# Two conditioned transformer blocks on eight cores: second norm's modulation at the start, layer 1's gate rows in its attention

## The chip, the cores and the metric

The kernel is one program for one Trainium2 chip, run on 8 of its cores at once. The cores don't talk to each other: each takes one token tile of 128 tokens out of one batch and computes everything that this tile needs. The metric is the device time in microseconds of the slowest core.

## What is computed

Two transformer blocks over x of shape (2, 512, 144), with a condition c of shape (2, 144). D is 144, there are 16 heads of 9 features, and the hidden size is 576. Cut to what matters:

```python
mod = silu(c) @ ada_w + ada_b                       # both layers
sh_msa, sc_msa, g_msa, sh_mlp, sc_mlp, g_mlp = split(mod, 6)
h = layer_norm(x) * (1 + sc_msa) + sh_msa
x = x + g_msa * attention(h)                        # softmax, 16 heads, output projection
h = layer_norm(x) * (1 + sc_mlp) + sh_mlp
x = x + g_mlp * (gelu(h @ fc1 + b1) @ fc2 + b2)     # layer 0
# layer 1: the last step is a mixture of 4 experts, top 2 by h @ w_gate
x = x + g_mlp * sum_e(cw[e] * (gelu(h @ w1[e] + b1[e]) @ w2[e] + b2[e]))
```

There are four norms, numbered 0 to 3 in the kernel: attention and feed-forward of layer 0, attention and experts of layer 1. Each has a shift and a scale that come out of c (the columns), and each block has two gates that also come out of c (the gate rows 0 to 3: attention and feed-forward of layer 0, attention and experts of layer 1).

## The kernel before

**Staging.** A core loads all 512 tokens of its batch as four tiles of 128. Layer 0 is computed for all four tiles, layer 1's keys and values for all four, and layer 1's queries, projection and experts only for the core's own tile (tile 0). Tiles are taken in two halves of two (u = 0 and 1).

**Order.** All is written out by hand, engine by engine, with semaphores between them; each engine runs its list in order. SyncE issues nearly all transfers at the start, in the order of the list (L227 to L250). Lines that matter:

- *Columns and modulation.* `columns(n)` (L632) is four VectorE multiply-and-sum instructions (L640) over the weights `ada_m` and `ada_r` of norm n with silu(c); `modulation(n)` (L643) makes scale and shift per feature of them (L647, L648, L650). Norm 0 is taken at the start (L692, L694); norm 1 at L726, after the last reduced queries of layer 0's attention and ahead of `modulated_parts(1, 0)` (L728), which applies scale and shift to the transposed tail features (L617, L618) and splits them in bf16 parts (L626 to L630). All weights of norms 1 to 3 come with two transfers (L239, L240).
- *Gate rows.* `gate_row(n)` (L876) is two fp32 matmuls on TensorE (L886, L887) that spread gate n over 128 rows of a PSUM bank; `gate_out(n)` copies it on ScalarE to `gates`, and GpSimd multiplies weights by it (L301): the output projection by gate 0 and 2 (`gate_proj`), the second feed-forward weights by gate 1, the experts' by gate 3. Rows 0 and 1 are taken in layer 0's attention, rows 2 and 3 in layer 0's feed-forward (L1195, L1198), in bank 1.
- *Layer 0's feed-forward.* Up: `up_main_features` (L1149) and `up_tail_features` (L1151); then gelu on ScalarE; then `down` (L1169, L1171) per tile; then on VectorE the residual (L681), the sums of the next norm (L569, L573, L578), on GpSimd `rstd` (L262), on VectorE `z` (L593) and the parts (L607), on TensorE their transposes (L841, L843, L848).
- *Attention.* Per pair of heads: scores for the maxima (`for_max`, L976, preceded by a number of warming matmuls whose result is unused, L833), the maxima on VectorE (L661), queries reduced by the maximum (POOL L286, L288; TensorE L1030; copy), scores again (L994), exponential on ScalarE (L459), outputs (L1048). After the last pair of a tile: copy `oS`, transposes L1060, reciprocal (L674), `o_tok`, transposes L1074, `oT`, projection L1079 and L1082.

Of the kernel before, what the change touches and what calls it, by code (L numbers as in the profile page):

```python
# [70 lines left out]
KEYS0_BANK = (6, 7, 7, 6)  # L71
KEYS1_BANK = ((0, 3), (1, 6))
V0_BANK = (4, 5)
GATE_BANK, GATE_COL = (6, 6, 1, 1), (0, D, 0, D)
LAST_BANK = 1
PROJ_BANK = ((6, 7, 6, 6), (7,))
UP_BANK = (4, 5, 0)
# [29 lines left out]
def two_blocks(nc, x, consts, ada_main, ada_tail, ada_gates, wqkv, w_tails, w_parts, wo, wo_tails, w1, w2, b2, out):  # L107
    ctx = ExitStack()
    with ctx:
# [73 lines left out]
        ps = ctx.enter_context(nc.psum_tensor("ps", [P, 8, 512], fp32))  # L183
        psb = [ps[:, n, :].bitcast(bf16) for n in range(8)]

        NAMES = """x_in0 x_in1 consts_in ada0_in ada1_in adag_in wq_in wq1_in wt0_in wt1_in wf_in wt2_in w1_in w2_in
        wo_in we_in w2e_in out_done
        ones_p cols_0 z_pad vs_pad qk_pad ones_o ones_h w_split h_split half_set table id_b silu_a one_v warm_v cb_tr cb_v cols_v mod_v gate_mm
        sp_q0 k00_ev gates_a gated qkv_mm v_mm qk_ev v_ev heads_tr oT_ev last_ev proj_mm x_new
# [35 lines left out]
        @block.sync  # L225
        def _(sp):
            sp.dma_start(X[:, 0:TU, :], x[:, 0:TU, :]).then_inc(s["x_in0"], 16)  # L227
            sp.dma_start(X[:, TU:T, :], x[:, TU:T, :]).then_inc(s["x_in1"], 16)
            sp.dma_start(ada_m[:, 0, :, :], ada_main[:, 0, :, :]).then_inc(s["ada0_in"], 16)
            sp.dma_start(ada_r[0:TAIL_ROWS[0], 0, :, :], ada_tail[0:TAIL_ROWS[0], 0, :, :]).then_inc(s["ada0_in"], 16)  # L230
            sp.dma_start(wq_m[:, 0, :], wqkv[0]).then_inc(s["wq_in"], 16)
            for r in (0, RG):
                sp.dma_start(w_tail[r:r + RG, 0:3 * D], w_tails[:, 0:3 * D]).then_inc(s["wt0_in"], 16)
            sp.dma_start(ada_g[:, :], ada_gates[0:P, :]).then_inc(s["adag_in"], 16)
            sp.dma_start(ada_gt[:, :], ada_gates[P:D + 1, :]).then_inc(s["adag_in"], 16)
            sp.dma_start(w_rest[:, 0:W_GATE], w_parts[:, 0:W_GATE]).then_inc(s["wf_in"], 16)
            sp.dma_start(wo_m[:, :, :], wo.rearrange("l p f -> p l f")).then_inc(s["wo_in"], 16)
            sp.dma_start(wo_t[:, :, :], wo_tails.rearrange("l p f -> p l f")).then_inc(s["wo_in"], 16)
            sp.dma_start(ada_m[:, 1:, :, :], ada_main[:, 1:, :, :]).then_inc(s["ada1_in"], 16)  # L239
            sp.dma_start(ada_r[:, 1:, :, :], ada_tail[:, 1:, :, :]).then_inc(s["ada1_in"], 16)  # L240
            for r in (0, RG):
                sp.dma_start(w_tail[r:r + RG, 3 * D:], w_tails[:, 3 * D:]).then_inc(s["wt1_in"], 16)
            sp.dma_start(wq_m[:, 1, :], wqkv[1]).then_inc(s["wq1_in"], 16)
            sp.dma_start(w1_m[:, 0:HID], w1[:, 0:HID]).then_inc(s["w1_in"], 16)
            sp.dma_start(w2_0[:, 0:NM0 - 1, :], w2[0:(NM0 - 1) * P, :].rearrange("(m p) d -> p m d", p=P)).then_inc(s["w2_in"], 16)
            sp.dma_start(w2_0[0:R0 + 1, NM0 - 1, :], w2[(NM0 - 1) * P:HID + 1, :]).then_inc(s["w2_in"], 16)
            sp.dma_start(w_rest[:, W_GATE:], w_parts[:, W_GATE:]).then_inc(s["wt2_in"], 16)
            sp.dma_start(w2_1[:, :, :], w2[HID + 1:, :].rearrange("(m p) d -> p m d", p=P)).then_inc(s["w2e_in"], 16)
            sp.dma_start(b2_row[:, :, :].rearrange("p e d -> p (e d)"), b2.partition_broadcast(P)).then_inc(s["w2e_in"], 16)
            sp.dma_start(w1_m[:, HID:], w1[:, HID:]).then_inc(s["we_in"], 16)  # L250

            sp.wait_ge(s["acc_v"], 2 * E)
            sp.dma_start(out, acc[:, :]).then_inc(s["out_done"], 16)
            sp.wait_ge(s["out_done"], 16)

        @block.gpsimd
        def _(pool):
# [45 lines left out]
            def gate_proj(l):  # L303
                pool.wait_ge(s["gates_a"], 2 * l + 1)
                gate(wo_m[:, l, :], gates[0:GD, 2 * l, :])
                gate(wo_t[:, l, :], gates[0:GL, 2 * l, :])
# [63 lines left out]
            split_experts(6)  # L370
            split_experts(7)
            rstd_of(1, 1)
            gate_proj(1)
            for u in range(U):
                rstd_of(2, u)
            pool.wait_ge(s["qk_ev"], 2 * T)
            split(pool, a[1]["spp"], 0, 1, slice(TU, T), slice(NH // 2, NH), sp_p)
            for n in range(NHG):
                max_parts(1, n)
            pool.wait_ge(s["w2e_in"], 32)  # L380
            pool.wait_ge(s["gates_a"], 4)
            for m in range(2):
                gate(b2_row[:, 2 * m:2 * m + 2, :], gates[:, 3:4, :].broadcast_to([P, 2, D]))
            for m in range(0, NM1, 2):
# [8 lines left out]
        def _(act):  # L393
# [133 lines left out]
                act.activation(hm0_last[0:R0, u, :], ps[0:R0, UP_BANK[2], 0:SU], ACT.Gelu).then_inc(s["gelu"], 1)  # L527

            gelu_out(0)
            gate_out(2)  # L530
            modulate(1, 1)
            gate_out(3)
            gelu_out(1)
            preload(ACT.Exp, 4)
            modulate(2, 0)
# [11 lines left out]
                values_out(1, t)  # L547
            keys_half_out(0, 1)
            keys_half_out(1, 1)
            less_out(0)  # L550
            for k in range(NU[1]):
                exponential(1, k)
# [10 lines left out]
        def _(v):  # L563
# [67 lines left out]

            def columns(n):  # L632

                v.wait_ge(s["ada1_in" if n else "ada0_in"], 32)
                v.wait_ge(s["cols_0"], 1)
                for k in range(2):
                    r = TAIL_ROWS[n] if k else P
                    for m in range(2):
                        col = (ada_r if k else ada_m)[0:r, n, m, :]
                        v.scalar_tensor_tensor(col, col, 1.0, silu_row[0:r, :], ALU.mult, ALU.mult,  # L640
                                               accum_out=cols[0:r, n, k, m:m + 1]).then_inc(s["cols_v"], 1)
# [52 lines left out]
            modulation(0)  # L694
            tails(0, 0)
            tails(0, 1)

            q = a[0]
            v.wait_ge(s["qk_pad"], 2)
# [23 lines left out]
            normalise_parts(1, 0)  # L723
            outputs(0, 2, 3, pv_bank(0, 2 * NHG))
            less_out(0, NGRP[0] - 1)
            columns(1)  # L726
            modulation(1)
            modulated_parts(1, 0)  # L728
            tail_parts(1, 0)
            residual(2, "proj_mm", 3, PROJ_BANK[0][2])  # L730
# [96 lines left out]
        def _(pe):  # L827
# [48 lines left out]
            def gate_row(n):  # L876

                pe.wait_ge(s["cb_v"], 2)
                pe.wait_ge(s["adag_in"], 32)
                if n == 0:  # L880
                    pe.wait_ge(s["k00_ev"], 1)
                    pe.wait_ge(a[0]["k0_ev"], 1)
                elif n == 1:
                    pe.wait_ge(s["gates_a"], 1)
                to, cs = ps[:, GATE_BANK[n], GATE_COL[n]:GATE_COL[n] + D], slice(n * D, (n + 1) * D)
                mm(to, cb_m[:, :], ada_g[:, cs], start=True, stop=False, skip_group_check=True)  # L886
                mm(to, cb_t[:, :], ada_gt[:, cs], start=False, stop=True, skip_group_check=True).then_inc(s["gate_mm"], 1)  # L887
# [110 lines left out]
            def less_queries(l, g):  # L998
# [25 lines left out]
                                pe.wait_ge(q["q_ev"], 6)  # L1024
                elif g == 0:
                    pe.wait_ge(q["q_ev"], 2)
                else:
                    pe.wait_ge(q["qm_ev"], g)
                for pp in range(2):
# [162 lines left out]
            pe.wait_ge(s["gated"], GATED_W2)  # L1192
            for t in tiles_of(1, 0):
                down(t)
            gate_row(2)  # L1195
            transpose_z(1, 1)
            pe.wait_ge(s["gates_a"], 3)
            gate_row(3)  # L1198
            pe.wait_ge(ln[1]["h"], 2)
            up_main_features(1, range(NM0 - 1))  # L1200
            pe.wait_ge(s["h_split"], 6)
            up_main_features(1, range(NM0 - 1, NM0))
            up_tail_features(1)
            pe.wait_ge(s["gates_a"], 4)
            down(TU)
            transpose_z(2, 0)
            down(TU + 1)
# [19 lines left out]
            keys_half(1, 1)  # L1227
            for i in range(NU[1] + LAG):
                if i < NU[1]:
                    for_max(1, i, 2 if i <= LAG else 1)  # L1230
                if i >= LAG + 3:
                    group_outputs(1, *divmod(i - LAG - 3, 2))
                if i >= LAG:
                    less_max(1, i - LAG)
                if i % 2 and 0 <= (i - 3) // 2 < NGRP[1]:
                    less_queries(1, (i - 3) // 2)
# [128 lines left out]
```

## Time and profile before

| | us |
|---|---|
| median of three runs | 148.74 (148.35 to 149.56) |
| the profiled execution | 149.97 |
| its span on the slowest core (core 4) | 148.2 |
| its spans on the eight cores | 145.7 to 148.2 |
| busy on core 4: TensorE, VectorE, ScalarE, GpSimd | 127.9, 102.6, 77.4, 71.4 |

A row of the profile names the engine (PE is TensorE, PEld its weight loads, DVE VectorE, ACT ScalarE, POOL GpSimd, SP SyncE), the line of the kernel, the operation, and what is written from what. Times are microseconds from the start of the span. The idle time of an engine ahead of an instruction stands in brackets, with the instruction that ended it.

### The profile page before, as it was taken

How to read it: one execution, taken by the hardware profiler on the slowest of the kernel's cores; microseconds unless marked ns; L12 is line 12 of the kernel's file. 1: busy time of each engine (PE TensorE's matmuls, PEld its weight loads, DVE VectorE, ACT ScalarE, POOL GpSimd, SP SyncE). 2: the span in 40 equal slices, each digit the busy share in tenths (PEclk: the TensorE clock that was granted, in tenths of full speed). 3: DMA queues.
4: the chain of work that ended last, by engine and by line, in shares of the span. 5: the costliest groups of instructions: out<-in, count | busy, mean ns of one | idle time of the engine just before them, and what ended most of it. 6: DMA issues, size and time to landing. Idle time of an engine off the chain costs nothing.

```text
span 148.2 us, 4554 instructions; the slowest of 8 cores (145.7 to 148.2 us)
## 1 busy us (share of the span) xinstructions
PE 127.9 (86%) x1541; PEld 78.8 (53%) x1547; DVE 102.6 (69%) x248; ACT 77.4 (52%) x116; POOL 71.4 (48%) x160
## 2 busy tenths in 40 slices
PE   5879988789999888888999999897987797688993
PEld 1245645445555554445567486744742355337982
DVE  0573878688899777878978288458439959535651
ACT  4513563778895766566777411821571578501510
POOL 7412676778877777776473022110501249910200
PEclk9999999999999999999999999996589999999999
DMA  3867999439800000000000000000000000000000
GB/s 77 181 198 202 242 226 186 125 111 98 322 7 4 4 0 7 0 2 4 0 4 4 0 0 0 9 0 0 0 0 0 4 0 4 0 0 0 7 0 20
DMA packets 5592, 7.59 MB, mean 51 GB/s; under 512 B 349, under 2 KB 4608, under 8 KB 5341
## 3 DMA queue, kind: packets, MB, share of 16 engines
q1 hardware_dynamic: 5427, 7.16, 20.6%
q8 instruction: 13, 0.21, 0.6%
q10 hardware_dynamic: 144, 0.15, 0.3%
q14 instruction: 8, 0.07, 0.2%
HBM read 7.24 MB, written 0.07 MB: 49 GB/s over the span
## 4 chain that ended last, share of the span: by engine, by line
PE 40%; POOL 21%; DVE 15%; issue 14%; ACT 3%; DMA 3%; POOLq 1%; DVEq 1%; ACTq 0%
POOL wR L269 5%; PE ps L1048 4%; DVE mx L661 4%; PE ps L1281 4%; POOL wR L271 4%; POOL w_rest L271 4%; PE ps L1169 3%; PE ps L1251 3%; PE ps L994 3%; DMA X<-in_x 3%; PE ps L976 2%; PE ps L858 2%; PE ps L1149 2%; PE ps L833 2%; PE ps L934 2%
## 5 line engine op out<-in xcount | busy, mean ns | idle before, releaser
L661 DVE TENSOR_REDUCE mx<-ps 128x2 f32<-128x1024 f32 x40 | 48.0, 1222 | 6.7 <-PE ps L976 6.1
L459 ACT ACTIVATE prob<-ps 128x1024 f32<-128x1024 f32 x40 | 40.3, 1024 | 11.1 <-PE ps L994 10.1
L1048 PE MATMUL ps<-prob,vS 128*32 128x128 f32 x640 | 25.4, 278 | 0.7 <-ACT prob L459 0.7
L833 PE MATMUL ps<-warm 128*128 128x512 bf16 x58 | 18.6, 430 | 3.4 <-DVE warm L683 1.6
L1048 PEld LDWEIGHTS ps<-prob,vS 128*32 128x32 f32 x640 | 15.2, 109 | 8.4 <-issue 7.0
L994 PE MATMUL ps<-qmT,kT 56*128 56x128 bf16 x320 | 16.5, 218 | 1.6 <-DVE qmT L666 0.8
L976 PE MATMUL ps<-kT,qT 54*128 54x512 bf16 x80 | 15.8, 383 | 1.6 <-ACT prob L459 1.1
L262 POOL TENSOR_TENSOR rstd<-ve,minus_half 128x2 f32<-128x2 f32 (+1 forms) x7 | 4.9, 697 | 20.4 <-DVE ve L578 20.4
L994 PEld LDWEIGHTS ps<-qmT,kT 56*128 56x128 bf16 x320 | 9.7, 94 | 8.8 <-issue 8.3
L286 POOL CAST qk<-mx 128x4 bf16<-128x4 f32 x20 | 4.0, 200 | 16.7 <-DVE mx L661 14.8
L833 PEld LDWEIGHTS ps<-warm 128*128 128x128 bf16 x64 | 6.1, 106 | 9.9 <-issue 7.4
L269 POOL TENSOR_SCALAR wR<-w_rest,cst 102x288 bf16<-102x288 f32 (+1 forms) x20 | 10.3, 516 | 1.9 <-POOL w_rest L271 1.7
L212 POOL CAST qk<-qk 128x432 bf16<-128x432 f32 (+2 forms) x8 | 4.0, 505 | 12.0 <-ACT qk L401 11.8
L301 POOL TENSOR_TENSOR w<-w,gates 128x288 f32<-128x288 f32 (+1 forms) x12 | 9.1, 789 | 0.0
L1030 PE MATMUL ps<-idb,qk 128*128 128x128 bf16 x40 | 5.6, 221 | 3.6 <-POOL qk L288 3.4
L401 ACT ACTIVATE qT<-ps 128x512 bf16<-128x512 bf16 (+1 forms) x8 | 5.6, 703 | 5.6 <-PE ps L907 3.2
L666 DVE COPY qmT<-ps 128x256 bf16<-128x256 bf16 x19 | 5.4, 285 | 4.4 <-PE ps L1030 4.4
L401 ACT ACTIVATE kT<-ps 128x1024 bf16<-128x1024 bf16 (+1 forms) x7 | 6.8, 967 | 3.3 <-PE ps L927 3.0
L407 ACT ACTIVATE hT<-ps,ab_b,ab_a 128x256 f32<-128x256 f32 (+1 forms) x7 | 3.7, 547 | 9.0 <-PE ps L841 5.2
L271 POOL TENSOR_TENSOR wR<-w_rest,wR 102x288 bf16<-102x288 f32 (+1 forms) x10 | 7.4, 744 | 1.5
L271 POOL TENSOR_TENSOR w_rest<-w_rest,wR 102x288 f32<-102x288 f32 (+1 forms) x10 | 7.3, 734 | 1.5
L976 PEld LDWEIGHTS ps<-kT,qT 54*128 54x128 bf16 x80 | 4.2, 93 | 7.0 <-issue 5.9
(148 smaller groups left out, 221.2 us busy)
## 6 DMA issues: line engine op xcount, KB each, us to landing
w<-in_w SPq DMA_DIRECT2D x1, 1296.0 KB, 20.9
w_m<-in_w SPq DMA_DIRECT2D x1, 1152.0 KB, 9.4
w_rest<-in_w_parts SPq DMA_DIRECT2D x1, 919.6 KB
ada_m<-in_ada_main SPq DMA_DIRECT2D x1, 435.0 KB
wq_m<-in_wqkv SPq DMA_DIRECT2D x2, 216.0 KB, 7.0
ada_r<-in_ada_tail SPq DMA_DIRECT2D x1, 346.6 KB
X<-in_x SPq DMA_DIRECT2D x2, 144.0 KB, 3.9
ada_g<-in_ada_gates SPq DMA_DIRECT2D x1, 288.0 KB
```

Source lines behind the costliest of these rows:

```text
L269: pool.tensor_scalar(part, rest, less[0:RP, 2 + n:3 + n], 1.0, ALU.mult, ALU.mult).then_inc(s["w_split"], 1)
L271: pool.tensor_tensor(part if n else rest, rest, part, ALU.subtract).then_inc(s["w_split"], 1)
L301: pool.tensor_tensor(to, to, by, ALU.mult).then_inc(s["gated"], 1)
L401: act.activation(out_, in_, ACT.Copy).then_inc(sem_, 1)
L459: act.activation(prob[:, g % PROBS, 2 * pp:2 * pp + 2, :, :], ps[:, b:b + 2, :].rearrange("p b (c q) -> p b c q", c=T), ACT.Exp, scale=1.0 ...
L661: v.reduce_max(mx[:, j % 2, 2 * n:2 * n + 2], ps[:, b:b + 2, :], AX.X, negate=True).then_inc(q["mx"], 1)
L833: mm(ps[:, bank, :], warm[:, 0:P], warm[:, :], start=True, stop=True)
L976: last = mm(ps[:, b + hh, :], qT[rows, j % 2, n, :], kT[rows, n, :], start=True, stop=True)
L994: last = mm(ps[:, b + hh, c * P:(c + 1) * P], kT[rows, k % NPAIR, c * P:(c + 1) * P], qmT[rows, g % 2, pp, :], start=True, stop=True)
L1030: last = pe.transpose(psb[other_bank(l, 2 * g + 3)][:, pp * P:(pp + 1) * P], qk[:, 0, j, 4 * m + 2 * pp:4 * m + 2 * pp + 2, :], idb[:, :])
L1048: last = mm(ps[RG * h:RG * (h + 1), bank, x * P:(x + 1) * P], vS[:, c, x, h, y * RG:(y + 1) * RG], prob[:, g % PROBS, h, c, :], start=(y = ...
L1281: last = mm(to, hm1[r0:r1, m * P:(m + 1) * P], w2_1[r0:r1, m, :], start=(lo == e * HID), stop=(lo + r1 - r0 == hi))
```

## The change

It has two parts. In the first, the columns and the modulation of norm 1 are computed right after the tails of norm 0, while VectorE would wait for the first copied queries and keys. For that the transfer of the columns' weights is divided: norm 1's weights are loaded with two transfers right behind layer 0's tail weights, those of norms 2 and 3 with two in the old place, under a semaphore of their own.

In the second, gate rows 2 and 3 are taken in layer 1's attention, after the maxima scores of units 1 and 2, in bank 7 instead of bank 1. One ScalarE copy takes both out, the first reduced queries of layer 1 (which also use bank 7) wait for it, and GpSimd gates layer 1's output projection after the reduced maxima of layer 1 instead of before norm 2's rstd. The numbers of warming matmuls ahead of the eight maxima scores go from 2, 2, 2, 2, 2, 1, 1, 1 to 2, 1, 0, 0, 1, 1, 1, 1. The core of the diff:

```diff
-GATE_BANK, GATE_COL = (6, 6, 1, 1), (0, D, 0, D)
+GATE_BANK, GATE_COL = (6, 6, 7, 7), (0, D, 0, D)
...
                 sp.dma_start(w_tail[r:r + RG, 0:3 * D], w_tails[:, 0:3 * D]).then_inc(s["wt0_in"], 16)
+            sp.dma_start(ada_m[:, 1, :, :], ada_main[:, 1, :, :]).then_inc(s["ada1_in"], 16)
+            sp.dma_start(ada_r[:, 1, :, :], ada_tail[:, 1, :, :]).then_inc(s["ada1_in"], 16)
...
-            sp.dma_start(ada_m[:, 1:, :, :], ada_main[:, 1:, :, :]).then_inc(s["ada1_in"], 16)
-            sp.dma_start(ada_r[:, 1:, :, :], ada_tail[:, 1:, :, :]).then_inc(s["ada1_in"], 16)
+            sp.dma_start(ada_m[:, 2:, :, :], ada_main[:, 2:, :, :]).then_inc(s["ada2_in"], 16)
+            sp.dma_start(ada_r[:, 2:, :, :], ada_tail[:, 2:, :, :]).then_inc(s["ada2_in"], 16)
...
             rstd_of(1, 1)
-            gate_proj(1)
...
             for n in range(NHG):
                 max_parts(1, n)
+            gate_proj(1)
             pool.wait_ge(s["w2e_in"], 32)
-            pool.wait_ge(s["gates_a"], 4)
...
             gelu_out(0)
-            gate_out(2)
             modulate(1, 1)
-            gate_out(3)
             gelu_out(1)
...
             keys_half_out(1, 1)
+            act.wait_ge(s["gate_mm"], 4)
+            copy(gates[:, 2:4, :], ps[:, GATE_BANK[2], 0:2 * D].rearrange("p (n d) -> p n d", n=2), s["gates_a"])
             less_out(0)
...
             tails(0, 1)
+            columns(1)
+            modulation(1)
...
             less_out(0, NGRP[0] - 1)
-            columns(1)
-            modulation(1)
             modulated_parts(1, 0)
...
                     pe.wait_ge(s["gates_a"], 1)
+                elif n == 2:
+                    pe.wait_ge(a[1]["q_ev"], 2)
...
                 elif g == 0:
                     pe.wait_ge(q["q_ev"], 2)
+                    pe.wait_ge(s["gates_a"], 3)
...
-            gate_row(2)
             transpose_z(1, 1)
-            pe.wait_ge(s["gates_a"], 3)
-            gate_row(3)
...
-            pe.wait_ge(s["gates_a"], 4)
             down(TU)
...
-                    for_max(1, i, 2 if i <= LAG else 1)
+                    for_max(1, i, (2, 1, 0, 0, 1, 1, 1, 1)[i])
+                if i in (1, 2):
+                    gate_row(1 + i)
```

## Rows read from the trace of the kernel before

**Rows 1.** All cores: span and mean granted TensorE clock.

```profile
core 4: 148.2 us, clock 0.977
core 5: 145.7 us, clock 1.000
```

**Rows 2.** Windows: stretch, length, busy by engine, granted clock, DMA; core 0, then 4.

```profile
102.00:105.00 3.00, 2.56 (x30) 1.53 (x28) 2.79 (x8) 1.88 (x4) 1.59 (x4) 1.00 0.00 0
...
102.00:105.00 3.00, 3.00 (x14) 1.49 (x13) 1.60 (x5) 0.47 (x2) 0.00 (x0) 0.50 0.00 0
```

**Rows 3.** Chain of waits, core 4: start, length, engine, tile, line.

```profile
13.50 0.41 ACT qk L401
...
74.83 0.59 DVE ada_m L640 x4
...
76.95 0.73 DVE ab_b L650
...
89.00 0.48 PE ps L886 x2
89.49 0.44 PE ps L887 x2
...
113.91 1.22 DVE mx L661
...
115.20 0.83 DVE mx L661
```

**Rows 4.** Rows in order of time, VectorE at the start: start, length, instruction.

```profile
8.76 0.30 DVE L640 SCALAR_TENSOR_TENSOR ada_m<-ada_m,silu_row 128x145 f32<-128x145 f32 x1
...
10.19 0.16 DVE L650 TENSOR_TENSOR ab_b<-ab_p,cols 128x2 f32<-128x2 f32 x1
...
10.53 1.13 DVE L601 TENSOR_SCALAR hR<-ps,ab_a,ab_b 64x256 f32<-64x256 f32 x2 [0.18 <-DVE ab_b L650]
...
14.00 0.40 DVE L212 CAST qk<-qk 128x144 bf16<-128x144 f32 x1 [2.35 <-ACT qk L401]
```

**Rows 5.** SyncE's issue, then transfers with median us from issue to landing.

```profile
3.63 0.89 SPq L233 DMA_DIRECT2D w_tail<-in_w_tails  x2
...
w_tail<-in_w_tails SPq DMA_DIRECT2D x2, 54.0 KB, 4.7
...
wq_m<-in_wqkv SPq DMA_DIRECT2D x1, 216.0 KB, 8.7
```

**Rows 6.** Rows in order of time, end of layer 0's attention, TensorE and VectorE.

```profile
76.10 0.38 PE L848 MATMUL ps<-cst,z 128*102 128x128 f32 x2
...
80.75 0.38 PE L1060 MATMUL ps<-cst,oS 128*128 128x128 f32 x2
...
81.33 0.26 DVE L674 RECIPROCAL rc<-ps 128x16 f32<-128x16 f32 x1
```

**Rows 7.** Rows in order of time, layer 0's feed-forward and first norm of layer 1.

```profile
87.80 0.56 DVE L607 TENSOR_SCALAR z<-X,mv,rstd 128x96 f32<-128x96 f32 x2
...
88.43 0.38 PE L848 MATMUL ps<-cst,z 128*102 128x128 f32 x2
...
94.23 0.62 DVE L593 TENSOR_SCALAR z<-X,mv,rstd 128x144 f32<-128x144 f32 x2 [0.94 <-POOL rstd L262]
...
95.15 0.27 PE L841 MATMUL ps<-cst,z 128*128 128x128 f32 x1
...
99.11 0.62 DVE L593 TENSOR_SCALAR z<-X,mv,rstd 128x144 f32<-128x144 f32 x2 [0.95 <-POOL rstd L262]
...
99.87 0.30 PE L841 MATMUL ps<-cst,z 128*128 128x128 f32 x1
```

**Rows 8.** Rows in order of time, layer 1's attention on TensorE; GpSimd's last rstd.

```profile
110.33 0.60 PE L833 MATMUL ps<-warm 128*128 128x512 bf16 x2
...
113.81 0.27 PE L1030 MATMUL ps<-idb,qk 128*128 128x128 bf16 x2 [0.84 <-POOL qk L288]
...
132.57 0.55 POOL L262 TENSOR_TENSOR rstd<-ve,minus_half 128x1 f32<-128x1 f32 x1 [2.93 <-DVE ve L578]
```

More of the change, by code:

```diff
@@ L184, in two_blocks @@
         psb = [ps[:, n, :].bitcast(bf16) for n in range(8)]
-        NAMES = """x_in0 x_in1 consts_in ada0_in ada1_in adag_in wq_in wq1_in wt0_in wt1_in wf_in wt2_in w1_in w2_in
+        NAMES = """x_in0 x_in1 consts_in ada0_in ada1_in ada2_in adag_in wq_in wq1_in wt0_in wt1_in wf_in wt2_in w1_in w2_in
         wo_in we_in w2e_in out_done
@@ L632, in columns @@
             def columns(n):
-                v.wait_ge(s["ada1_in" if n else "ada0_in"], 32)
+                v.wait_ge(s[("ada0_in", "ada1_in", "ada2_in", "ada2_in")[n]], 32)
                 v.wait_ge(s["cols_0"], 1)
```

## The prediction

> **What bounds the kernel now.** I read the view of all cores first [rows 1]. The profiled execution took 149.97 us: a span of 148.2 on its slowest core and 1.77 outside it. That core is 2.5 us longer than core 5. The windows say why [rows 2]: between 102 and 105 us core 4 had TensorE at 0.50, which is 1.2 of its two levels 1.2 and 2.4 GHz, while core 0 had 1.00. The stretches before 99 us look the same on all cores, so I read them on core 4 and keep in mind that a core without this fall would end near 146 + 1.8 = 147.8. The median of the three runs, 148.74, lies between the two; I take a saving found in the profiled execution off the median.
>
> Then the chain of waits, in order of time [rows 3]. The moved work is all on it: VectorE computes the columns from 74.83 and is done with the modulation at 76.95 + 0.72 = 77.67, so 2.84 us, and TensorE's last gate row takes 0.48 + 0.44 = 0.92 from 89.00. The reader is to see here that 2.84 + 0.92 and more stand on the chain, and then to distrust it: a chain names who came last, not how far behind the second was. So for each edit I look for the second one, in the time-ordered rows around it.
>
> **Part 1, columns and modulation of the second norm to the start: cost there.** The same instructions for the first norm (four sums, three small ones) run from 8.76 to 10.19 + 0.16 = 10.35, 1.59 us [rows 4], with GpSimd idle. In their new place they follow the two tails, which end at 10.53 + 1.13 = 11.66, and end at 13.25. VectorE waited 2.35 us there and its next instruction starts at 14.00, released by the first query and key copy. So they cost nothing, with 0.75 to spare, if their weights are in by 12.4. If that cover is gone, they push the splits on which the first keys wait, one for one.
>
> Their two transfers are now issued right behind the layer 0 tail weights, that is from about 4.52 to 5.5. The transfers issued at 3.63 to 4.52 landed 4.7 us after issue (median), and the layer 1 query weights, issued some 9 us later behind a far longer queue, took 8.7 [rows 5]. The new ones land between 5.0 + 4.7 = 9.7 and 5.0 + 8.7 = 13.7. The near end is that of the neighbour in the queue, so I take 9.7 to 10.5. The change also issues two transfers more and moves the gate weights, the feed-forward tail weights and the output weights two places back on SyncE's queue, about 0.9 us; the first of them to be used are the gate weights, between the maxima scores of the layer 0 attention, well behind 14.0, so nothing. What is left of the columns' weights goes in the old place.
>
> **Part 1, the gain.** Without its columns VectorE can take the normalised parts as soon as TensorE has transposed them, 76.10 + 0.38 = 76.48, so at about 76.6 and not 77.85: some 1.3 us earlier [rows 6]. All that it does there (four steps of the bf16 parts, a residual, a tile's sums) moves by 1.3 up to the reciprocal of the last tile at 81.33. That waits for a second thing: TensorE's transposes of the last outputs, which end at 80.75 + 0.38 = 81.13 and hang on the last exponentials, not on VectorE. So of 2.84 us on the chain 1.3 becomes a lead, and of the lead only 81.33 - 81.13 = 0.20 can be cashed, less the time that a semaphore takes. Bounds 0 and 0.20; I take 0.10. The rest turns into VectorE waiting before the reciprocal. The GpSimd splits beside it may become a little shorter; they are not last.
>
> **Part 2, gate rows out of the feed-forward.** TensorE sheds two gate rows, ScalarE two copies, GpSimd the gating of the output weights. Main features of the second half can start when ScalarE's hT is there, about 89.0, instead of 89.93. TensorE gains 0.9. But VectorE's line beside it gains nearly nothing: its parts end at 87.80 + 0.56 = 88.36. A transpose follows VectorE by 0.14 (99.11 + 0.62 = 99.73, then 99.87), so the second tail transpose could start at 88.50; the pair that began at 88.43 for 0.38 with 0.27 for one started it at 88.54: 0.04, call it 0.05 with bounds 0 and 0.05. From there the parts, two residuals, sums, rstd and the next z (94.23 + 0.62 = 94.85) are VectorE's and GpSimd's, unchanged in length. TensorE's transpose of the second z started at 95.15 behind its own work; it can start at 94.85 + 0.14 = 94.99 [rows 7]. So the 0.9 shrinks to 0.16, bounds 0.1 and 0.9, and TensorE waits for z instead. The second down tile, the last residual and the whole head of layer 1 hang on this and move by 0.10 + 0.05 + 0.16 = 0.31.
>
> **Part 2, gate rows into the attention.** Six warming matmuls go (2, 2, 2, 2, 2, 1, ... become 2, 1, 0, 0, 1, 1, ...) and two gate rows of at most 0.92 come. Two warming matmuls took 0.60, so one 0.3 [rows 8]. Walked in order from 110.33: maxima scores 1 at about 110.6 for 0.3, row 2 from 110.92 to 111.84, scores 2 at 111.84, row 3 from 112.16 to 113.08, scores 3 at 113.08 for 0.4. VectorE takes them at 113.91 [rows 3], so they are in time by 0.4. The new wait is at the first reduced queries (bank 7 is shared): ScalarE's copy of both rows starts about 113.2, takes 0.41 as the copy of 288 columns in [rows 3], and is seen at 113.8. The transposes stood at 113.81, waiting 0.84 for GpSimd. A dead heat: cost 0, bounds 0 and 0.3. Behind that wait stand scores 4 and the first exponential. ScalarE has nothing else to do there.
>
> Scores 4 have one warming matmul fewer ahead of them. VectorE's maxima start every 1.13 to 1.14 us, but the fifth came at 115.20 instead of 113.91 + 1.14 = 115.05, for want of those scores. 0.15 can be had; bounds 0 and 0.15, and with the dead heat I take 0.10. On GpSimd the output weights' gating (two, some 1 us) now stands before that of the expert weights, whose end moves from 129.6 to 130.6; the next that GpSimd owes is the last rstd at 132.57, before which it was idle for 2.93 (so the gating ended at 129.64), and the projection comes long after its weights. Nothing.
>
> **Sum.** 0.10 + 0.05 + 0.16 + 0.10 = 0.41 us. Profiled execution 149.97 - 0.41 = 149.56; median 148.74 - 0.41 = 148.33.
>
> **Rivals.** A: the chain is right as a price list. If the last outputs and z were not second so closely, VectorE's 1.3 and TensorE's 0.9 would both be cashed: 148.74 - 2.2 = 146.5. For it speaks that both stand on the chain of waits; against it rows 6 and 7. Chance 0.10.
>
> B, on the other side: the clock. Taking the gate rows away leaves TensorE with four short transposes between 87.5 and 89 and with a new wait before z near 94.5, all ahead of the gap around 100 us after which core 4 fell. If that makes some core fall in most executions, the profiled one is typical: 149.97 - 0.41 = 149.6; if it falls in the feed-forward too, at a further 2.5, 152. Core 4 is 2.5 us late with 3 us at the low level for certain and perhaps twice that; half to one us more of it eats the gain. Against it: seven of eight cores came through the gap at 1.00, and before 88.9 the gate rows were among dense matmuls. Chance 0.12. The Trainium skill (TensorE: Matmul & The Clock Gate, Part 4) says that transposes do not count as TensorE activity in the way matmuls do; by that rule what is left at 87.5 to 89 keeps nothing warm and B is the forecast, 149.6. The trace shows only that core 0 still had 1.00 behind the gap near 100 us.
>
> C: the columns' weights land at 13.7. The columns end at 15.3 instead of 14.0 and the head of the kernel is 1.3 late: 148.33 + 1.3 = 149.6. It costs from a landing after 12.4 on. Chance 0.08.
>
> D: the dead heat is lost. The first reduced queries come 0.3 to 0.9 late (0.9 if a gate row more than I count stands ahead of them): 148.6 to 149.2. Chance 0.10.
>
> The forecast holds the remaining 0.60, with 148.0 to 148.7.
>
> **How the numbers follow.** Predicted 148.3. The range of eight in ten takes in C, D and the milder B above, and part of the way to A: 147.3 to 149.8. About 1% (1.5 us) is what a measurement of this kernel can tell from no change. Faster by over 1% is A and a trace of spread, 0.11; slower by over 1% (above 150.2) the harder half of B and a little spread, 0.08; the same 0.81.
>
> **What would show it.** Right: the new columns near 11.6 to 13.2 with no wait before them and the first split at 14.0; VectorE idle for about 1 us before the reciprocal near 81.2, released by TensorE's transposes; main features at 89.0; TensorE idle before the transposes at 94.9, released by VectorE's z; the fifth maximum 1.14 after the fourth. Wrong: the first split later than 14.1; the first reduced queries released by ScalarE and late; a granted clock at 0.50 on several cores before 100 us; or a reciprocal a full microsecond earlier, which would be A.

## The result and the profile after

The changed kernel took 155.23 us in the median (154.75 to 156.1, 4 runs) beside 149.15 for the kernel before on the same chip: a ratio of 1.042 [1.034, 1.049]. It is 6 us slower; 148.3 was predicted, with 149.8 as the upper end. The profiled execution took 156.1. Here and below a time is the median of all runs of a kernel, while a ratio (with its 95% interval in brackets) leaves out executions that were markedly slower than the same kernel's best.

All cores of the changed kernel, beside [rows 1]:

```profile
core 2: 154.2 us, clock 0.953
core 5: 151.1 us, clock 0.977
core 7: 151.4 us, clock 0.955
```

No core is near the 145.7 of [rows 1], and none has kept the full clock. So two things are to be found: some 5 us on the core that lost least, and a clock that fell on all eight. The chain of waits of core 2, the core with the longest span, gives the place at once:

```profile
122.37 0.23 PE ps L1034 x2
122.90 7.90 DVE ada_m L641 x4
130.81 0.47 DVE ada_r L641 x4
...
135.62 4.31 PE ps L834 x10
```

L641 is the column sum, and these are the columns of the fourth norm (number 3), which the change did not touch. Nothing in the prediction speaks of them. VectorE of core 5 in order of time, behind the last fused queries:

```profile
119.63 0.29 DVE L667 COPY qmT<-ps 128x256 bf16<-128x256 bf16 x1 [1.94 <-PE ps L1034]
119.84 7.67 DVE L641 SCALAR_TENSOR_TENSOR ada_m<-ada_m,silu_row 128x145 f32<-128x145 f32 x1
...
127.44 0.30 DVE L641 SCALAR_TENSOR_TENSOR ada_m<-ada_m,silu_row 128x145 f32<-128x145 f32 x1
...
128.75 0.26 DVE L675 RECIPROCAL rc<-ps 128x16 f32<-128x16 f32 x1
```

and GpSimd of the same core:

```profile
118.12 0.49 POOL L303 TENSOR_TENSOR wo_m<-wo_m,gates 108x144 f32<-108x144 f32 x1
118.57 0.48 POOL L303 TENSOR_TENSOR wo_t<-wo_t,gates 37x144 f32<-37x144 f32 x1
119.02 1.54 POOL L303 TENSOR_TENSOR b_row<-b_row,gates 128x288 f32<-128x288 f32 x2
120.52 6.82 POOL L303 TENSOR_TENSOR w<-w,gates 128x288 f32<-128x288 f32 x9
```

One sum takes 7.67 us and the next, of the same shape, 0.30. It ends 0.17 us after GpSimd's stream of products does (120.52 + 6.82 = 127.34). It is so on all eight cores: 5.85 to 7.67 us, the longer the earlier the sum meets the stream. VectorE of core 5 in the kernel before, which the prediction did not show:

```profile
119.98 0.29 DVE L666 COPY qmT<-ps 128x256 bf16<-128x256 bf16 x1 [1.94 <-PE ps L1030]
120.19 0.77 DVE L640 SCALAR_TENSOR_TENSOR ada_m<-ada_m,silu_row 128x145 f32<-128x145 f32 x1
...
120.90 0.90 DVE L640 SCALAR_TENSOR_TENSOR ada_m<-ada_m,silu_row 128x145 f32<-128x145 f32 x1
...
125.47 0.26 DVE L674 RECIPROCAL rc<-ps 128x16 f32<-128x16 f32 x1 [0.60 <-PE ps L1060]
```

and its GpSimd:

```profile
118.48 1.56 POOL L301 TENSOR_TENSOR b_row<-b_row,gates 128x288 f32<-128x288 f32 x2
119.99 7.10 POOL L301 TENSOR_TENSOR w<-w,gates 128x288 f32<-128x288 f32 x9
```

There the same sums lie beside the same products and take 0.77 to 0.90, about one for each product. That too is almost three times the 0.30 of the start in [rows 4], where GpSimd was idle: the conflict was in the old trace, in a mild form. In the changed kernel the reciprocal comes at 128.75 and not 125.47, and TensorE waits for it:

```profile
129.68 0.43 PE L1078 MATMUL ps<-cst,o_tok 128*108 128x128 f32 x1 [4.02 <-DVE o_tok L677]
```

In this wait the clock falls. Windows of core 5: stretch, length, busy by engine, granted clock, DMA:

```profile
124.00:128.00 4.00, 1.06 (x5) 0.46 (x5) 4.00 (x7) 1.87 (x3) 3.34 (x5) 1.00 0.00 0
128.00:132.00 4.00, 2.32 (x7) 1.18 (x7) 1.53 (x8) 0.00 (x0) 0.00 (x0) 0.70 0.00 0
132.00:136.00 4.00, 4.00 (x10) 1.52 (x11) 1.54 (x6) 0.00 (x0) 0.55 (x1) 0.50 0.00 0
```

Every core had 0.50 (1.2 GHz) for some of the time from 128 to 139. Four (0, 1, 4, 7) had it for some of the time from 110 to 123 too, ahead of TensorE's wait, and two (2, 6) from 44 to 51. Core 0:

```profile
108.00:112.00 4.00, 3.53 (x18) 1.71 (x17) 4.00 (x4) 0.63 (x2) 0.42 (x2) 0.91 0.00 0
112.00:116.00 4.00, 4.00 (x27) 1.53 (x26) 3.17 (x4) 2.21 (x3) 0.62 (x3) 0.50 0.00 0
```

### The profile page after: what moved, and what is told of

Same layout as the page of the kernel before. It is cut to its first block, busy times and chain, and to the rows that moved or that the text cites. A ratio compares the mean times of both kernels' runs of the same rounds, so it can differ in the third digit from the quotient of the medians.

```text
span 154.2 us, 4541 instructions; the slowest of 8 cores (151.1 to 154.2 us)
## 1 busy us (share of the span) xinstructions
PE 130.1 (84%) x1535; PEld 79.0 (51%) x1541; DVE 107.2 (70%) x248; ACT 77.4 (50%) x115; POOL 70.5 (46%) x160
## 4 chain that ended last, share of the span: by engine, by line
PE 52%; DVE 24%; issue 13%; ACT 4%; POOL 2%; DMA 2%; DVEq 1%; ACTq 0%; POOLq 0%
PE ps L1052 11%; PE ps L997 6%; DVE ada_m L641 6%; DVE mx L662 5%; PE ps L979 5%; PE ps L834 4%; PE ps L1283 3%; PE ps L1253 3%; ACT prob L460 3%; PE ps L1034 2%; DMA X<-in_x 2%; PE ps L1153 2%; PE ps L859 2%; PE ps L1086 2%; PE ps L1083 2%
## 5 line engine op out<-in xcount | busy, mean ns | idle before, releaser
L1052 PE MATMUL ps<-prob,vS 128*32 128x128 f32 x640 | 26.5, 287 | 0.7 <-ACT prob L460 0.7
L834 PE MATMUL ps<-warm 128*128 128x512 bf16 x52 | 19.5, 493 | 3.4 <-DVE warm L684 1.6
L1052 PEld LDWEIGHTS ps<-prob,vS 128*32 128x32 f32 x640 | 15.9, 112 | 9.2 <-issue 7.7
L997 PE MATMUL ps<-qmT,kT 56*128 56x128 bf16 x320 | 17.0, 223 | 1.9 <-DVE qmT L667 1.3
L979 PE MATMUL ps<-kT,qT 54*128 54x512 bf16 x80 | 16.5, 400 | 1.9 <-ACT prob L460 1.5
L641 DVE SCALAR_TENSOR_TENSOR ada_m<-ada_m,silu_row 128x145 f32<-128x145 f32 x8 | 9.5, 1225 | 0.1
```

The costliest lines, as they stand in the source:

```text
L834: mm(ps[:, bank, :], warm[:, 0:P], warm[:, :], start=True, stop=True)
L979: last = mm(ps[:, b + hh, :], qT[rows, j % 2, n, :], kT[rows, n, :], start=True, stop=True)
L997: last = mm(ps[:, b + hh, c * P:(c + 1) * P], kT[rows, k % NPAIR, c * P:(c + 1) * P], qmT[rows, g % 2, pp, :], start=True, stop=True)
L1052: last = mm(ps[RG * h:RG * (h + 1), bank, x * P:(x + 1) * P], vS[:, c, x, h, y * RG:(y + 1) * RG], prob[:, g % PROBS, h, c, :], start=(y = ...
```

## The experiments

Three questions: what holds the sum, what the held sum costs, and why the clock falls ahead of it. "Low cores" below are the cores per execution whose mean granted clock is under 0.995; the kernel before had 0.7 to 1.5 of them in the four sets of runs (medians 148.9, 149.1, 148.1, 148.2). "Clean cores" are those at 0.997 or more; their mean span tells the time without falls of the clock, 145.8 for the kernel before. Where few cores stayed clean this mean is rough: nine in a_pool_early and in a_rotate, eleven in a_warm20 and in a_one_gap. To "take turns" is what the sums do in the kernel before: each gets its place beside one product. A sum is "held" when it ends only with the stream.

**Which part of the change.** GpSimd's order alone, on the kernel before (b_pool_move):

```diff
             rstd_of(1, 1)
-            gate_proj(1)
...
                 max_parts(1, n)
+            gate_proj(1)
             pool.wait_ge(s["w2e_in"], 32)
```

> The kernel before with one edit: GpSimd gates layer 1's output projection after the four reduced maxima of layer 1, right ahead of the bias and expert gating, as in the changed kernel. Gate rows, columns and warming matmuls stay as before. Theory S (stall): in the changed kernel the first column sum of norm 3 took 7.67 us on core 5, to the end of GpSimd's gating, where it took 0.77 before; the 1 us by which the gating stream moved is enough to do that. Then here too the first sum takes over 5 us, the projection comes 3.5 to 4.5 us later, the granted clock falls after it, and the time is 153 to 156. Rival W (work on TensorE): the loss comes from the gate rows in the attention or from their absence in the feed-forward; then this kernel stays at 149, within 1%.

154.47 us, 1.038 [1.030, 1.046]; the first sum took 7.66 to 7.68 on all cores. Moving two small products on GpSimd gives nearly the whole loss, 5.6 of 6.1 us. Part 1 alone (b_part1: the transfers, columns(1) and modulation(1) as in the changed kernel):

> The kernel before with part 1 alone: norm 1's columns and modulation at the start, their weights loaded there. Theory S: the start and layer 0 are as forecast, 0.1 us gained, and norm 3's sums meet GpSimd as before (0.8 to 0.9 us each): 149.0, between 148.3 and 149.7. Rival P (part 1 takes part in the loss, by its transfers or by a shift of VectorE against GpSimd): 152 or more.

149.43, 1.004 [0.999, 1.008]; sums of 0.76 to 0.90, clean cores 145.83. No gain or cost shows. It had 2.5 low cores per execution beside 1.5 of the kernel before; whether that is more than chance these runs don't tell. Two ways to keep the rest of the change but part sums and products: the products ahead of the last two maxima (a_pool_early), or the columns of norm 3 where those of norm 2 stood, and these one place earlier still (a_rotate):

```diff
             for n in range(NHG):
+                if n == 2:
+                    gate_proj(1)
                 max_parts(1, n)
-            gate_proj(1)
```

> The changed kernel with one edit: GpSimd gates layer 1's output projection ahead of the third reduced maxima, in a wait of 1.7 us, so that its bias and expert gating starts where it did before. Theory S: norm 3's sums take 0.8 to 0.9 us each again, the clock stays at 1.00 on most cores, and what is left is the forecast's saving of 0.4: 148.2 to 149.0. Rival W: the loss stays, 154 or more. Rival between: the stall hangs on a phase of tenths of a microsecond and strikes some cores, 150 to 154.

> The changed kernel with columns and modulation of norms 2 and 3 each moved one place earlier: norm 2's where norm 1's stood before (end of layer 0's attention, 2.8 us beside GpSimd's splits), norm 3's where norm 2's stood (feed-forward, under the wait for rstd, 1.0 us). No sum is left beside the gating stream, which stays where the change put it. Theory S: no stall, clock at 1.00, 147.8 to 148.8; the last reciprocal of layer 0's attention is again led by VectorE. Rival W: 154 or more.

For a_rotate the edit was:

```diff
             less_out(0, NGRP[0] - 1)
+            columns(2)
+            modulation(2)
             modulated_parts(1, 0)
...
-            columns(2)
+            columns(3)
...
-            modulation(2)
+            modulation(3)
...
             less_out(1, NGRP[1] - 1)
-            columns(3)
-            modulation(3)
```

151.17, 1.017 [1.008, 1.027], and 150.78, 1.016 [1.006, 1.025]. The stall is gone in both, as expected, but the times lie above my ranges (149.0 and 148.8 at most): 1.6% stays. Clean cores took 145.83 and 145.47, so what stays is not in them: there were 5.8 low cores per execution in each. The 145.47 is the one place where a part of the forecast saving (0.3 us) shows in a span.

**The clock.** The kernel before with only the warming counts of the changed one (b_warm8):

```diff
-                    for_max(1, i, 2 if i <= LAG else 1)
+                    for_max(1, i, (2, 1, 0, 0, 1, 1, 1, 1)[i])
```

> The kernel before with only the warming counts of the changed kernel's layer-1 rounds (2, 1, 0, 0, 1, 1, 1, 1 instead of 2, 2, 2, 2, 2, 1, 1, 1); gate rows, columns and GpSimd's order as before, so no stall of a column sum. Theory W (with fewer warming matmuls the granted clock falls in layer 1's attention on more cores): several cores per execution below 1.000, with falls between 108 and 122 us, and 150 to 151 us. Theory P (the falls come from part 1 of the change, or from chance): clocks as in the kernel before (one or two low cores per execution), and the same time within 1%, 148.5 to 149.5.

151.28, 1.018 [1.013, 1.023], 8.0 low cores: theory W. In its profile all eight cores fall between 110 and 115 and stay low to between 120 and 125; two of them, 3 and 4, had 0.50 from 100 to 107 as well, as core 4 of [rows 2]. Core 0 of it:

```profile
108.00:112.00 4.00, 1.84 (x11) 0.50 (x8) 4.00 (x4) 0.38 (x1) 0.42 (x2) 0.83 0.00 0
112.00:116.00 4.00, 4.00 (x34) 1.78 (x32) 3.00 (x5) 2.05 (x2) 0.83 (x4) 0.50 0.00 0
```

and core 0 of the kernel before:

```profile
108.00:112.00 4.00, 3.16 (x17) 0.79 (x16) 3.56 (x4) 0.04 (x1) 0.42 (x2) 1.00 0.00 0
112.00:116.00 4.00, 3.08 (x33) 1.38 (x34) 3.86 (x5) 2.43 (x3) 0.68 (x4) 1.00 0.00 0
```

In these rounds TensorE waits for VectorE's maxima, and the warming matmuls are what it does meanwhile: 3.16 us of 4 against 1.84. Busy time alone doesn't decide it, though: core 0 of the changed kernel was busy for 3.53 us in that stretch and fell (above), core 0 of a_rotate for 3.50 and kept 1.00. What the runs show is how often a core falls with which counts. Then the rotated version with all warming matmuls back (a_rotate_w) or most of them (a_rotate_mid):

```diff
-                    for_max(1, i, (2, 1, 0, 0, 1, 1, 1, 1)[i])
+                    for_max(1, i, (2, 1, 1, 2, 2, 1, 1, 1)[i])
```

> The changed kernel with rotated columns (those of norm 2 after the queries of layer 0, those of norm 3 in norm 2's place) and the warming counts of before (2, 2, 2, 2, 2, 1, 1, 1), with the gate rows still in layer 1's attention. Theory W: the falls at 110 to 122 us are gone; the time comes to 148.3 to 149.3, with the cores that keep the full clock at 145.5 to 146. Theory P: falls as in the rotated version without the warming matmuls (5.8 low cores per execution), 150.5 to 151. If the gate rows lengthen the rounds the fast cores are at 146 or more.

> The changed kernel with rotated columns and warming counts of 2, 1, 1, 2, 2, 1, 1, 1 in layer 1's rounds (10 before the last three as 2, 1, 0, 0, 1 had 4, and 2, 2, 2, 2, 2 had 10, this has 8). Theory W: falls of the clock between 108 and 122 us are rare, one to three low cores per execution, with the cores at full clock between 145.5 (fewest) and 146.3 (all warming matmuls): 148.3 to 149.5 us. Rival: the two matmuls of a gate row don't replace warming ones and falls stay at five or six low cores per execution, 150.5.

149.87, 1.005 [1.001, 1.009], with 2.1 low cores and clean ones at 146.32 (above the 149.3 that I gave); and 149.08, 1.001 [0.998, 1.005], with 1.5 and 145.86. In neither profile did a core fall from 108 to 122. So two gate rows don't stand in for six warming matmuls but about do for two, and with all of them back the clean cores take 0.5 us longer. The rest of the pieces: the changed kernel without part 1 and without the stall (a_part2_early), and part 1 with the rotation, gate rows and warming as before (b_rotate):

> The changed kernel without part 1 (columns of norm 1 back before layer 0's attention output) and with the gate products on GpSimd ahead of its last two maxima, so that nothing stalls: what is left are the gate rows and the warming counts in layer 1's attention. Theory W: low clocks from 110 to 122 us only, none of the falls at 44 to 51 us, 150 to 151. Theory P (part 1 makes the falls at 44 to 51): clocks as before, 148.8 to 149.5.

> The kernel before with part 1 of the change and the rotation of the other columns (norm 2's behind the last fused query of layer 0, norm 3's in norm 2's place, none at the end); gate rows left in the feed-forward, warming as before. Stall theory: no sum stands beside GpSimd's gating of the output weights, so that the four sums of 0.77 to 0.90 us are gone from the end and the reciprocal of norm 3 comes no earlier than TensorE's transposes let it; 0.3 to 0.5 us less on cores at the full clock, 145.3 to 145.6. Theory W: clocks as before, 148.2 to 148.8. Theory P: low clocks on most cores, 150 to 151.

150.86, 1.017 [1.008, 1.026], with 5.0 low cores, two of eight falling at 112 (my theory W held) and two at 44 to 51 (which it excluded, and which therefore come without part 1 too); and 148.97, 1.000 [0.996, 1.004]. Taking the slow sums from the end brought nothing, against my 0.3 to 0.5 us: clean cores 145.78. The sums had been hidden behind TensorE's transposes, for which the reciprocal waited 0.60 in the kernel before.

**What holds the sum.** Each of GpSimd's products on w made to wait for the one before (a_gaps), and norm 3's sums with their second input read from PSUM (a_psum_in; its columns of norm 3 are then not those of the reference, and only its times count):

```diff
+                pool.wait_ge(s["gated"], GATED_B2 + m // 2)
                 gate(w2_1[:, m:m + 2, :], gates[:, 3:4, :].broadcast_to([P, 2, D]))
```

```diff
-  v.scalar_tensor_tensor(col, col, 1.0, silu_row[0:r, :], ALU.mult, ALU.mult,
+  v.scalar_tensor_tensor(col, col, 1.0, ps[0:r, 7, 0:D + 1] if n == 3 else silu_row[0:r, :], ALU.mult, ALU.mult,
```

> The changed kernel in which each of GpSimd's eight products on w waits for the end of the one before it, so that its stream has a gap between two products (before, they are issued back to back). Theory S (the first column sum of norm 3 finds no turn while GpSimd's products follow each other without a gap): the sum comes through in a gap, at most 0.9 us each in place of 7.67, the reciprocal of norm 3 comes about where it came before, and the time falls by 3 to 4 us to 151 to 152, as in the version with the products ahead of the maxima (151.2). Rival R (what holds the sum is the load of the shared memory whatever the gaps, or the sum waits for the end of the whole stream by a semaphore): the sum still takes 6 to 8 us, and the time stays at 155.

> The changed kernel with the second input of norm 3's four column sums read from PSUM (bank 7) in place of silu_row in SBUF; the columns of norm 3 are then not those of the reference, and all else is as in the changed kernel. Theory T (VectorE's operation is held since it reads two inputs from SBUF, beside GpSimd's products): the sums take about 0.3 to 0.4 us each and do not stall, and the time falls to 151 to 152. Rival R (any operation of VectorE on SBUF is held beside the stream): 6 to 8 us for the first of them as before, 155 us.

a_gaps (nine products wait, where the expectation says eight): 151.86, 1.028 [1.018, 1.037], no sum over 0.95 us, so a gap in the stream lets a sum through. With 5.5 low cores per execution it is no faster than the other versions without the stall. a_psum_in: 155.00, as slow as the changed kernel, so its time goes against my expectation; its rows say why. VectorE, core 5:

```profile
122.15 0.29 DVE L641 SCALAR_TENSOR_TENSOR ada_m<-ada_m,ps 128x145 f32<-128x145 f32 x1
...
122.82 0.30 DVE L641 SCALAR_TENSOR_TENSOR ada_r<-ada_r,ps 102x145 f32<-102x145 f32 x1
...
123.23 6.47 DVE L648 SCALAR_TENSOR_TENSOR ab_a<-cols,cst 128x2 f32<-128x2 f32 x1
```

GpSimd's products ran from 121.36 to 129.68 there. The sums with one input in PSUM pass beside them at full speed, and the next instruction with both inputs in SBUF, of two columns, is held to the end. So it is the two SBUF inputs, not the size. The Trainium skill (SBUF — State Buffer, "Who interferes with whom") says so in a rule: a VectorE instruction with two SBUF inputs contends with a GpSimd instruction that reads SBUF, one with at most one such input doesn't (outside its 2-port performance modes). The trace agrees with both halves.

But why turns of 0.8 us in the one kernel and 7.67 in the other? First, the phase, that is the time from the start of the first product on w to the start of the first sum (b_shift1: a memset of one column ahead of GpSimd's products):

```diff
             pool.wait_ge(s["gates_a"], 4)
+            pool.memset(idle[:, 6:7], 0.0).then_inc(s["half_set"], 1)
```

> The kernel before with one memset of a single column on GpSimd ahead of its products of the expert weights, which shifts their start by 0.05 to 0.2 us against VectorE's four column sums. Theory F (whether a sum takes turns with the products or is held to their end hangs on the phase at which it starts): the sums meet the products 0.1 to 0.2 us earlier in a product or in b_row's second one, and some cores may show a sum of 6 us or more. Rival H (it hangs on whether the stream of b_row and w is met late enough, not on a tenth of a microsecond): four sums of 0.77 to 0.90 us on all cores as before.

149.93 in its one run, sums of 0.80 to 0.90 on all cores, though it moved the phase by only 0.04 us. b_warm8 says more: its phases are 0.86 to 2.13 us and its sums always took turns; those of the changed kernel are -0.69 to 1.15, and its first sum was held every time. Core 7 has 1.14 in the one and 1.15 in the other. Not the phase, then. What stands ahead of the products in the changed kernel is wo_m and wo_t, on 108 and 37 of 128 partitions. On the kernel before, two products to a tile that nobody reads, on 108 and 37 partitions (b_partial) or both on 128 (b_full, with (P, P) for (GD, GL) below):

```diff
             pool.wait_ge(s["gates_a"], 4)
+            for m, r in enumerate((GD, GL)):
+                pool.tensor_tensor(junk[0:r, m, :], gates[0:r, 2, :], gates[0:r, 3, :], ALU.mult).then_inc(s["half_set"], 1)
```

> The kernel before with two more products on GpSimd (to a tile that nobody reads) straight ahead of those of the expert biases, on 108 and on 37 partitions, as those of the output weights are in the changed kernel. Theory D: the first column sum that meets the stream is held to its end, 5.8 to 7.7 us, and the time is 154 to 155. Rival Q (it hangs on what the products work on, or on the gate rows' copy): four sums of 0.9 us at most, 149 us.

> As the version with two more products, but each on all 128 partitions. Theory D: GpSimd's parts stay in step, the four sums take 0.77 to 0.90 us each, 149 us. Rival L (a sum is held when the stream that it meets is long enough, 13 products instead of 11): held for 5.8 to 7.7 us and 154 to 155 us, as with the partial products.

b_partial: 154.06 (two runs), 1.036 [1.029, 1.044]. VectorE, core 5:

```profile
120.48 7.68 DVE L643 SCALAR_TENSOR_TENSOR ada_m<-ada_m,silu_row 128x145 f32<-128x145 f32 x1
```

b_full: 148.79, 1.002 [0.997, 1.006]:

```profile
120.29 0.92 DVE L643 SCALAR_TENSOR_TENSOR ada_m<-ada_m,silu_row 128x145 f32<-128x145 f32 x1
```

The sums start 0.69 to 0.71 us ahead of the first product on w in both, and the two added products take 0.94 us in both. Only the partitions differ, and on all eight cores they decide. One more run puts one wait between the partial products and the rest in the changed kernel (a_one_gap):

```diff
             gate_proj(1)
+            pool.wait_ge(s["gated"], GATED_WO1)
             pool.wait_ge(s["w2e_in"], 32)
```

> The changed kernel with one wait on GpSimd between its products of the output weights and those of the expert biases and weights (for the end of the former), the rest of its stream back to back. Theory D (the products of the output weights, on 108 and on 37 of 128 partitions, leave GpSimd's parts out of step, so that no moment between two products is free for VectorE; one wait brings them into step): the sums take turns with the products as before, at most 0.9 us each, and 151 to 152 us. Rival P (a sum is held whenever the stream in which it falls has no wait between products): still 5.8 to 7.7 us for the first sum that starts after the wait, and 155 us.

150.73, 1.012 [1.005, 1.019]; the sums take turns again, 0.37 to 0.90 each, and what stays goes with 5.3 low cores per execution (clean ones 145.66). The row of GpSimd on core 0 that tells the price of the wait, 0.20 us:

```profile
119.84 1.62 POOL L303 TENSOR_TENSOR b_row<-b_row,gates 128x288 f32<-128x288 f32 x2 [0.20 <-POOL wo_t L303]
```

The Trainium skill (GPSIMD Engine Reference, 2.1 Instruction dispatch) says that GpSimd has eight cores of its own, and that each serves its own 16 partitions and starts the next instruction when it is done with its share, without waiting for the others. By that, partial products would leave some of these inner cores ahead, and from then on one of them would always be reading. The three runs (b_partial, b_full, a_one_gap) agree with this reading; rows show GpSimd only as a whole, so it is argued and not shown.

**What it costs.** The changed kernel with 20 warming matmuls in the wait instead of 3 (a_warm20):

```diff
             outputs_to_tokens(1, 0)
-            keep_warm(3, 3)
+            keep_warm(3, 20)
```

> The changed kernel with 20 warming matmuls in place of 3 between the last projection's eviction and the last heads' transposes of layer 1, so that TensorE works through part of the stall, at 0.21 to 0.25 us each about 4 us of the wait; they lie inside the 4.02 us that TensorE waits for norm 3 and so cost nothing by themselves if they end before about 129.6. Theory C (part of the loss is the clock that falls in the stall and is still half in the output's first matmuls): no fall at 128 to 138 us, the warming matmuls and the expert layer's matmuls at 0.21 and not 0.42 us, and 2 to 2.5 us less, 152.5 to 153.5. Rival N (the loss is the wait alone): 154.5 to 156, whatever the clock.

153.61, 1.033 [1.025, 1.041]: just above the range that I gave, but every core keeps the clock from 122 to 144. Clean cores took 149.37, so the stall alone costs 149.37 - 145.79 = 3.6 us. The clock lost in it is the step from 1.042 to 1.033 on the slowest core, some 1.3 us. It is more on a core that falls nowhere else. Core 5 of the changed kernel and core 1 of a_warm20 both start the transposes behind the stall at 129.68, and the next norm's transposes follow like this (the first row is of the changed kernel, the second of a_warm20):

```profile
136.66 0.27 PE L842 MATMUL ps<-cst,z 128*128 128x128 f32 x1
134.46 0.30 PE L842 MATMUL ps<-cst,z 128*128 128x128 f32 x1 [0.41 <-DVE z L594]
```

That is 2.2 us, and the spans are 151.1 and 149.0. Stall and fall together, 3.6 + 2.1 = 5.7 us, are about what b_pool_move lost (5.6). The fewer warming matmuls cost 1.2 to 1.8% where nothing stalls (a_one_gap, b_warm8), some 1.7 to 2.7 us, but only the remaining 0.5 us in the changed kernel, since the stall swallows most of it: on core 7, which fell ahead of it, the last queries came 3.2 us later than on core 5 (122.84 and 119.63), but its sum was held for 5.85 us and not 7.67, and the reciprocal came only 1.4 us later (130.14 and 128.75).

## Why the prediction was wrong, by its steps

**The step that failed** is the end of part 2: the output weights' gating "now stands before that of the expert weights ... Nothing". I followed GpSimd's line to its next debt (the last rstd) and TensorE's need of the weights, and both were right. I did not ask what VectorE does beside that stream. The prediction's own method, a price for each moved instruction, can't see it: the two products kept their length of 0.5 us. What was to be had ahead of it: the prediction itself gives 2.84 us for the columns beside GpSimd's splits and 1.59 for those of the start, "with GpSimd idle", and doesn't ask why; and on core 5 four sums of 0.77 to 0.90 at 120.19 beside the stream, where [rows 4] has 0.30. That two partial products make a held sum of one that took turns, no row of before showed; but the line at risk could be seen, and it should have been a rival, with the stream's length as its worst price. What the runs showed in place of "Nothing": a sum held for up to 7.67 us, 3.6 us of stall and some 2 us of clock.

**The second step that failed** is "six warming matmuls go": they were priced by their 0.3 us each and not by what they keep. Rival B named the clock but put the cause in the feed-forward, with the fall there or at the gap around 100 us, where nothing of the kind came. b_warm8 shows the place: layer 1's rounds from 107. That the 151.28 of that run lies in the rival's 149.6 to 152 is luck. One of the prediction's signs of being wrong did come, 0.50 on more than one core before 100 us (cores 2 and 6, 44 to 51), but such falls come without the change as well (last section). Where the rival put its fall, from 87 to 108 us, every core of the changed kernel had 1.00 with the gate rows gone. By the rule cited there (the Trainium skill, TensorE: Matmul & The Clock Gate, Part 4) that stretch was the danger; the trace shows no fall in it.

**The other steps** (core 5; "earlier" is counted from the first split of queries, at 13.16 before and 13.02 after):

- The columns at the start lay in the wait: 10.59 to 12.17, sums of 0.30, and the wait ahead of the split shrank from 2.35 to 0.85 without moving it. Rival C is out.
- The lead at the end of layer 0's attention became a wait for TensorE's transposes, as forecast, of 0.54 us and not of about 1:

```profile
80.21 0.26 DVE L675 RECIPROCAL rc<-ps 128x16 f32<-128x16 f32 x1 [0.54 <-PE ps L1064]
```

  It gained 0.09, for 0.10 forecast. Rival A is out.
- The 0.05 and the 0.16 of the feed-forward did not come. Main features started 0.81 earlier, and as forecast nearly all of it was lost again; TensorE did wait for VectorE's z (0.39 us at 93.59), also as forecast. But z of layer 1 came 0.11 earlier and the last residual 0.12, for 0.31, so that of the 0.21 only 0.03 came, below the lower bound of 0.1 as well. The second down tile began 0.19 earlier but took 1.22 us and not 1.15 for its main matmuls.
- The attention's gain of 0.10 came: the six maxima took 6.91 and not 7.02, and the last queries were copied 0.21 earlier. The dead heat was one, lost by a hair: the maxima began 0.11 earlier, but the first reduced queries kept their place, now with ScalarE's copy as the releaser. That is within the bounds of 0 and 0.3, and nothing behind it paid for it:

```profile
111.16 0.27 PE L1034 MATMUL ps<-idb,qk 128*128 128x128 bf16 x2 [0.47 <-ACT gates L402]
```

So 0.21 of the 0.41 us was there at 119.6, and two other things took 6 us behind it and around it.

## What to carry to other kernels

Before an instruction of GpSimd is moved or added, look at which VectorE instructions with two SBUF inputs run beside its stream; if one takes two or three times what it takes alone, keep partial-partition products out of that stream, or put one wait behind them (0.2 us here). A warming matmul is not free to trade for real work of the same length: count what the engine does in the stretch where it waits, and try the removal by itself. If a gain is as small as 0.4 us, the risk in what else shares the stretch outweighs it.

## What the runs showed of the hardware

- A VectorE instruction with two SBUF inputs beside back-to-back GpSimd products took turns (starts 0.71 to 0.84 us apart, one product each) when the products used all partitions, and was held for up to 7.68 us when partial ones led the stream, even with two columns (6.47). One wait on GpSimd behind the partial ones brought the turns back (a_one_gap). GpSimd paid little for the turns: nine products took 7.10 us with and 6.83 without (b_rotate).
- Falls of the clock in layer 0's attention, at 44 to 52 us on one to four cores, came with part 1 alone (b_part1), without part 1 (a_part2_early) and with neither part (b_shift1, two cores), so they don't need the change. No run here tells what sets them off, nor whether part 1 makes them more frequent; that stays open, and so does which of the two partial products, the one on 108 or the one on 37 partitions, is enough for the hold.
- No version beat the kernel before; the two nearest are b_rotate (1.000) and a_rotate_mid (1.001).
